# Placing one batch's linear map behind the scores in the last unit of a two-layer graph attention kernel

## The edit

The linear map of batch 2 in the last unit is issued behind the scores of batches 2 and 3 instead of ahead of side groups 10 and 11. The ring order, ScalarE's `lin_hi` copy and VectorE's addition and `lin_lo` of that batch are moved to match; on VectorE `output_bias(v, 0)` and `output_stats(u, 0)` also go behind the two `attention_low`. All other units are untouched.

```diff
--- before.py
+++ after.py
@@ -108,10 +108,8 @@
     RING_ORDER = [("g", k) for k in range(NG)] + [("l", b) for b in range(QB)]
     RING_ORDER_LAST = ([("g", k) for k in range(0, 6)]
                        + [("l", 0), ("l", 1)]
-                       + [("g", k) for k in range(6, 10)]
-                       + [("l", 2)]
-                       + [("g", k) for k in range(10, 12)]
-                       + [("l", 3)])
+                       + [("g", k) for k in range(6, 12)]
+                       + [("l", 2), ("l", 3)])
 
 
     RING_ORDER_FIRST = [("g", k) for k in range(RING)] + [("l", b) for b in range(QB)]
@@ -645,13 +643,13 @@
             sides(u, 8)
             context(u, 1)
             sides(u, 9)
-            linear(u, 2)
             sides(u, 10)
             sides(u, 11)
             scores(u, 2, range(HC - 1))
             scores(u, 3, range(HC - 1))
             scores(u, 2, range(HC - 1, HC))
             scores(u, 3, range(HC - 1, HC))
+            linear(u, 2)
             linear(u, 3)
             context(u, 2)
             context(u, 3)
@@ -831,10 +829,10 @@
             normalise(u, 1)
             sides_high(u, 10)
             sides_high(u, 11)
-            linear_high(u, 2)
             relu_out(0)
             exponentials(u, 1)
             exponentials(u, 2)
+            linear_high(u, 2)
             relu_out(1)
             attention_high(u, 1)
             attention_high(u, 2)
@@ -1174,19 +1172,19 @@
             output_stats(v, 3)
             output_moments(v, 0)
             sides_low(u, 10)
-            linear_sum(u, 2)
             sides_low(u, 11)
-            linear_low_last(2)
             select_scores(u, 1)
             select_scores(u, 2)
             mask_scores(u, 1)
             mask_scores(u, 2)
+            linear_sum(u, 2)
             attention(u, 1)
-            output_bias(v, 0)
             attention(u, 2)
-            output_stats(u, 0)
+            linear_low_last(2)
             attention_low(u, 1)
             attention_low(u, 2)
+            output_bias(v, 0)
+            output_stats(u, 0)
             output_moments(u, 0)
             linear_low_last(3)
             layer_stats(u, 2)
```

## The computation

```python
# H = 384, S = 128 nodes, B = 128 graphs, L = 2 layers; all float32
h = x
for l in range(L):
    m_left  = einsum('bsh,oh->bso', h, W_left[l])
    m_right = einsum('bsh,oh->bso', h, W_right[l])
    u_left  = einsum('bih,bjh->bij', h, m_left)  / sqrt(H)
    u_right = einsum('bih,bjh->bij', h, m_right) / sqrt(H)
    u = u_left * adj_tri + u_left * diag_mask + u_right * swapaxes(adj_tri, 1, 2)
    e = exp(u) * adj
    attention = e / (sum(e, axis=2, keepdims=True) + 1e-10)
    h_lin = einsum('bsh,oh->bso', h, W_lin[l]) + b_lin[l]
    ctx = matmul(attention, h_lin)
    h = relu(layer_norm(ctx, ln_a[l], ln_b[l]))      # std with ddof=1, eps 1e-3
out = layernorm(x + h)                               # eps 1e-5
```

## Baseline

| what | value |
| --- | --- |
| time, median of 2 runs | 221.81 us (221.35 to 222.28) |
| the profiled execution's own time | 222.06 us |
| its span, slowest core (all cores) | 220.3 us (218.1 to 220.3) |
| busy share of the span | PE 94%, DVE 74%, ACT 51%, POOL 50% |
| granted TensorE clock, mean per core | 0.982 to 0.987 |

### One profiled run, no edit

One profiled execution on the slowest core, in us unless ns is written; L12 is line 12 of the kernel. 1 busy time (PEld: TensorE's weight loads), 2 busy tenths in 40 slices (PEclk: granted clock), 3 DMA queues, 4 the chain that ended last, 5 costly groups with the idle time before them and its releaser, 6 DMA issues.

```text
span 220.3 us, 3327 instructions; the slowest of 8 cores (218.1 to 220.3 us)
## 1 busy us (share of the span) xinstructions
PE 207.1 (94%) x1171; PEld 185.5 (84%) x1171; DVE 162.0 (74%) x359; ACT 112.3 (51%) x208; POOL 109.6 (50%) x117
## 2 busy tenths in 40 slices
PE   7799999999999999999999999999999999999920
PEld 2588997899889998899888997899888998999810
DVE  2448886469653886469689954669689986999994
ACT  3449717431648236431569208770578227752761
POOL 2004965562364513262339592274139654397931
PEclk9999999999999999999999999999999999999995
DMA  5999760200224002330223001800120044120033
GB/s 111 274 302 342 151 227 0 98 1 0 63 77 151 1 14 78 84 112 0 63 76 106 0 0 45 244 0 0 52 76 19 0 117 173 73 72 0 0 143 143
DMA packets 11408, 19.22 MB, mean 87 GB/s; under 512 B 1792, under 2 KB 8960, under 8 KB 11392
## 3 DMA queue, kind: packets, MB, share of 16 engines
q1 hardware_dynamic: 11104, 18.82, 28.2%
q10 hardware_dynamic: 288, 0.20, 0.6%
HBM read 12.72 MB, written 3.15 MB: 72 GB/s over the span
## 4 chain that ended last, share of the span: by engine, by line
PE 76%; DVE 14%; issue 4%; DMA 3%; ACT 2%; POOLq 0%; POOL 0%; ACTq 0%; DVEq 0%
PE ps_r L484 17%; PE ps_r L485 17%; PE ps_r L483 17%; PE ps_u L483 4%; PE ps_u L485 4%; PE ps_u L484 4%; DMA z_t<-w_flat 3%; PE ps_c L589 2%; PE ps_c L591 2%; PE ps_c L590 2%; DVE stat_o L1028 2%; DVE y L1020 2%; PE ps_r L530 1%; DVE y L1006 1%; DVE lin L892 1%
## 5 line engine op out<-in xcount | busy, mean ns | idle before, releaser
L1226 POOL TENSOR_TENSOR lin_lo<-lin,lin_hi 128x384 fp32r<-128x384 f32 x30 | 32.8, 1108 | 48.1 <-ACT lin_hi L710 48.1
L484 PE MATMUL ps_r<-h_lo,ws_hi 128*128 128x512 f32 (+1 forms) x144 | 52.4, 364 | 0.0
L485 PE MATMUL ps_r<-h_hi,ws_lo 128*128 128x512 f32 (+1 forms) x144 | 52.3, 363 | 0.0
L483 PE MATMUL ps_r<-h_hi,ws_hi 128*128 128x512 f32 (+1 forms) x144 | 52.3, 363 | 0.0
L881 DVE TENSOR_TENSOR g_lo<-ps_r,g_hi 128x512 fp32r<-128x512 f32 (+1 forms) x52 | 31.8, 624 | 27.0 <-ACT g_hi L700 26.8
L700 ACT ACTIVATE g_hi<-ps_r 128x512 fp32r<-128x512 f32 (+1 forms) x52 | 28.0, 546 | 20.7 <-PE ps_r L485 19.2
L1221 POOL TENSOR_TENSOR h_lo<-h,h_hi 128x512 fp32r<-128x512 f32 x21 | 29.3, 1407 | 18.0 <-ACT h_hi L670 18.0
L710 ACT ACTIVATE lin_hi<-lin 128x384 fp32r<-128x384 f32 x31 | 15.5, 524 | 35.8 <-DVE lin L892 35.8
L484 PE MATMUL ps_r<-wl_lo,h_hi 128*128 128x384 f32 x96 | 32.2, 335 | 0.0
L483 PE MATMUL ps_r<-wl_hi,h_hi 128*128 128x384 f32 x96 | 32.2, 335 | 0.0
L485 PE MATMUL ps_r<-wl_hi,h_lo 128*128 128x384 f32 x96 | 32.1, 335 | 0.0
(11 more groups left out here) (112 smaller groups left out, 379.2 us busy)
## 6 DMA issues: line engine op xcount, KB each, us to landing
h<-z_t SPq DMA_DIRECT2D x64, 48.0 KB, 1.9
h<-x_t SPq DMA_DIRECT2D x3, 768.0 KB, 8.0
x_res<-x_nat SPq DMA_DIRECT2D x3, 768.0 KB, 5.9
out<-y SPq DMA_DIRECT2D x2, 768.0 KB, 4.0
y<-w_lin_t SPq DMA_DIRECT2D x2, 576.0 KB, 8.5
masks<-adj_pair SPq DMA_DIRECT2D x4, 256.0 KB, 3.4
adj_nat<-adj_pair SPq DMA_DIRECT2D x4, 256.0 KB, 4.8
h<-x_t SPq DMA_DIRECT2D x3, 256.0 KB, 6.6
```

Source lines behind the costliest of these rows:

```text
L483: pe.matmul(out_ap, a_hi, b_hi, start=first, stop=False)
L484: pe.matmul(out_ap, a_hi, b_lo, start=False, stop=False)
L485: return pe.matmul(out_ap, a_lo, b_hi, start=False, stop=last)
L1226: nc.gpsimd.tensor_tensor(lin_lo[u % 2][:, b, :], lin32[:, b, :], lin_hi[u % 2][:, b, 0:H].bitcast(fp32), ALU.subtract).then_inc(lin_lo_do ...
```

## On the chip

The kernel now needs 0.91% more time.

The changed kernel takes 223.68 us (223.10 to 224.88, 11 runs) against 221.76 us of the kernel before in the same comparison. The ratio is 1.0091, with a 95% interval of 1.0065 to 1.0117: about 2.0 us slower (1.4 to 2.6). Ratios here are taken over fast executions alone, as some executions fall into a slower state, so a ratio need not equal the quotient of the two medians beside it. Its profiled execution took 223.87 us; the span is 222.1 us on the slowest core (219.2 to 222.1), the granted TensorE clock 0.980 to 0.987 of full speed per core, against 0.982 to 0.987 before; between 204 and 212 us, where the kernels differ, it was 1.00 on the slowest core in both. So the clock doesn't explain the difference.

What follows compares the result with a forecast made beforehand. The prediction took TensorE to bound the kernel up to its last fifteen microseconds, and VectorE to set the end behind that. Statistics of context 2 about 1.4 us later gave 221.8 + 1.4 = 223.2 us, range 221.8 to 224.2.

Steps and rivals of the forecast that it cites:

- TensorE's head start: TensorE's last two side groups end 1.56 us earlier, but ScalarE's g_hi copies stay at 204.14 behind its normalisation.
- The scores end 0.46 us earlier: On TensorE, scores end near 206.16, 0.46 us earlier, as VectorE's last g_lo moves from 205.35 to about 204.9.
- VectorE waits at the moved addition: VectorE waits there for linear 2 until about 207.8, where before it had done that work by 206.0.
- 3.5 us of VectorE work and waits behind it: VectorE, from the moved addition to context 2's statistics: 3.2 us of instructions, some 0.3 us for ScalarE's lin_hi and p_hi.
- The end moves by 1.4 us: Context 2's statistics begin near 211.2 instead of 209.81; with the tail unchanged, the end moves by about 1.4 us.
- The clock: TensorE's clock falls during its new idle time, making the kernel slower by over 2%; chance 0.04.

## Afterwards

### Why the prediction was right, and what it had not separated

The forecast was 223.2 us in a range of 221.8 to 224.2; 223.68 us were measured, and the direction was right. Point by point:

- **TensorE's head start is not used: right.** The forecast said that TensorE's last two side groups would end 1.56 us earlier and that ScalarE would read them no sooner. ScalarE copies them (`g_hi`) behind a normalisation that waits for VectorE's `nb_ln`, a 0.90 us instruction up to which VectorE's list is the same in both kernels. The copies begin 1.50 us behind its start in both. The Trainium skill, page "TensorE: Matmul & The Clock Gate", section "Architectural detail: the array is 16× 32×32, not 1× 128×128", states that the queues of ScalarE and VectorE are strictly first in, first out; this case's traces agree, as the copy stays behind the normalisation although its data are there.
- **The scores end 0.46 us earlier: right.** Counted from `nb_ln`, TensorE leaves them at 3.52 us against 3.98, and does linear 2 from 206.16 to 207.73 in the times of before, where 206.16 to 207.7 was forecast.
- **VectorE waits at the moved addition: right.** A start near 207.8 was forecast, in the times of the trace of before; 208.20 was seen in a trace shifted by 0.27 us, thus 207.93. The wait shows as 0.80 us.
- **3.5 us of VectorE work and waits behind it: right in sum, in part by luck.** 211.74 - 208.20 = 3.54 us. The small output statistics took 0.98 us (210.33 to 211.31) and not 0.7, while the waits for ScalarE that show took 0.19 and not 0.3, and the two `p_lo` and the second `lin_lo` 0.41 and 0.43 us and not 0.5 each.
- **The end moves by 1.4 us: a little short.** The statistics of context 2 and the last normalisation both moved by 1.65 us in the traces. The forecast's own terms give 207.8 + 3.5 = 211.3, which it put at 211.2; measured, in the same times, is 207.93 + 3.54 = 211.47. The measured times give 2.0 us, with 1.4 to 2.6 as interval. What of the 2.0 lies beyond the tail's 1.65 us can't be told from noise.
- **The clock: right to leave out of the sum.** A fall in TensorE's new idle time was the forecast's case for a slowdown over 2%. The granted clock was 1.00 between 204 and 212 us on the slowest core of both kernels, which is the level of 2.4 GHz.

What the forecast did not separate is how much of this is TensorE's doing. It put the loss down to the wait for the late linear map, and named neither the wait for the scores (0.78 us in the changed kernel) nor what the output work was worth in its old place. The theory that with TensorE put back the loss would vanish fell. With TensorE alone put back, the addition, `lin_hi`, `lin_lo` and output work left in their new places, the distance on VectorE from the start of `nb_ln` to its statistics of batch 2's context was 8.20 us, still 1.03 above the 7.17 of before (the changed kernel has 8.83), and the kernel took 222.62 us against 221.91.

**The main cause is VectorE's order of work.** From the last side groups to the end it goes through one list in order, and before the change nearly every wait in that list was covered by work that was ready: its timeline shows one wait, of 0.26 us, between the last `g_lo` and the statistics of context 2. The change takes ready work from ahead of waits for TensorE and ScalarE and puts it behind them:

| what is late | distance, us | above before, us |
| --- | --- | --- |
| nothing (kernel before) | 7.17 | |
| addition, lin_hi and lin_lo of batch 2 | 7.66 | 0.49 |
| output work | 7.69 | 0.52 |
| both, TensorE as before | 8.20 | 1.03 |
| linear map on TensorE, addition and lin_lo | 8.33 | 1.16 |
| all (changed kernel) | 8.83 | 1.66 |

The three parts add up: 0.49 us for the place of the addition and `lin_lo`, which had covered the wait for the scores (now 0.78 us idle); 0.50 to 0.54 us for the place of the output work; 0.63 to 0.67 us for the linear map itself. The last isn't the map's own end either: with TensorE as in the changed kernel, but the attention products and `p_lo` ahead of the addition and `lin_lo`, the distance fell from 8.83 to 8.19 us.

The output work is not only a matter of covered waits. Moved alone in the kernel before, it left a wait of 0.29 us for ScalarE's `p_hi`. But when it was put back alone in the changed kernel, 0.21 of the 0.50 us came from `nb_o`, which takes 0.36 us where it was moved and 0.15 us where it was put back, 0.11 from `stat_o` no longer standing directly ahead of the aggregation that needs it, and 0.09 from `lin_lo` no longer standing directly ahead of `p_lo`; the waits for ScalarE gave 0.08.

Of these places only that of the output work was a free choice. The scores need the last `g_lo`, and the moved map comes behind the scores, so an addition left ahead of that `g_lo` on VectorE would wait for ever.

The sizes rest on the traces. The ratios of the five rows are 1.0012, 1.0007, 1.0024, 1.0050 and 1.0091. The first two don't exclude zero, the 1.03 us of the third lies just above its interval (0.04 to 1.02 us), and the last two agree with the table within their intervals.

The gain that the earlier side groups might have given, up to 1.56 us, shrank to 0.46 us in two queues. Reading the groups at once, ahead of the normalisation and of two output instructions, made the tail only 0.41 us shorter: TensorE then still waited 0.60 us for the low part of group 9, which VectorE begins after the long `nb_ln`. Whether a kernel with that obstacle gone too would beat the one before was not tried.

### What to carry to other kernels

On an engine that works its list in order, count the waits ahead of the point that sets the end, and ask of each moved instruction which wait it covered in its old place. An instruction with its input long ready is not neutral wherever it goes: 0.98 us of such work taken from ahead of the wait for the scores lengthened this tail by 0.49 us, with TensorE's list as it was. Work moved earlier on one engine pays only if the next engine's list lets it be read; look there first for an instruction in front of it that waits for something else.

### What the runs showed of the hardware

`nb_ln` takes 0.16 us for batch 0 and 0.89 to 0.90 us for batch 1, in every run, and this long one holds up group 9. It ends with an instruction of GpSimd that was started a little earlier. GpSimd in the kernel before:

```profile
202.50 1.01 POOL L1248 TENSOR_TENSOR y<-y,row_tab 128x384 f32<-128x384 f32 x1 [0.71 <-ACT y L768]
```

It ends at 203.51, `nb_ln` at 202.64 + 0.90 = 203.54. In the changed kernel `nb_o` took 0.36 us where it was moved and ended at 210.69, GpSimd's residual addition, in the following line, at 210.67; in the run that put it back between the attention products, where GpSimd was idle, it took 0.15 us. It is not the place in the list that counts: in the kernel before, in that same place, it took 0.38 us and ended at 208.30, GpSimd's residual addition at 207.27 + 1.01 = 208.28.

```profile
209.81 0.86 POOL L1258 TENSOR_TENSOR y<-y,h 128x384 f32<-128x384 f32 x1 [1.32 <-ACT y L757]
```

The Trainium skill, page "SBUF — State Buffer", section "Who interferes with whom", states that a VectorE instruction with two SBUF inputs contends with a GpSimd instruction that reads SBUF. The trace agrees: both small instructions have two such inputs and end within 0.03 us of GpSimd's. No run removed the GpSimd instruction, so that it is the cause of the long durations was read from these coincidences and not tested. `lin_lo` of batch 2, a 128x384 instruction with two such inputs, took 0.56 us in every run, also in the kernel before, where it overlapped GpSimd's 128x4 instruction.
